# A graph attention layer on one core: TensorE's program without loops, adjacency loads on GpSimd's queue, three operand buffers, an operand stage without GpSimd

### What does this kernel compute?

```python
h = maximum(layernorm(x), 0)
h = einsum('ni,hif->hnf', h, W)
s1 = einsum('hnf,hf->hn', h, a1)
s2 = einsum('hnf,hf->hn', h, a2)
scores = leaky_relu(s1[:, :, None] + s2[:, None, :], 0.2)
scores = where(adj[None] > 0, scores, -9e15)
att = softmax(scores, axis=-1)
out = einsum('hnm,hmf->hnf', att, h)
return x + elu(transpose(out, (1, 0, 2)).reshape(N, H * F))
```

### What does the change do?

TensorE's and SyncE's programs of the main stage are written out for all 48 steps, with constants for the counts. The adjacency loads move from SyncE's queue to GpSimd's, together with the loads and stores of rows that were there before. A third buffer is added for operand chunks, so that a chunk is asked for when the one three before it has been used. In the operand stage VectorE takes over what GpSimd did, both scalings and both subtractions. The six mask chunks of a step come one at a time. The diff, cut to its core:

```diff
@@ the buffers
+    CHUNKS = NU // CH
+    SLOTS = 3
-        parts, ring_at = carve(arena, ring_at, (2, CH, 2, 2, 2 * FE), f16, 2)
+        parts_ring = []
+        for _ in range(SLOTS - 1):
+            chunk, ring_at = carve(arena, ring_at, (CH, 2, 2, 2 * FE), f16, 2)
+            parts_ring.append(chunk)
...
+        chunk, at4 = carve(scratch, at4, (CH, 2, 2, 2 * FE), f16, 2)
+        parts_ring.append(chunk)
@@ the operand stage
-            @block.gpsimd
-            def _(pool):
...
             @block.vector
             def _(dve):
+                def scale(u, k, which):
+                    to, by = ((e_scaled[:, k % 2], em), (f_scaled[:, k % 2], fm))[which]
+                    nc.vector.tensor_tensor(to, hx[:, bass.ds(2 * u, 2)], factor(by, u), ALU.mult).then_inc(
+                        scaled_ready[which], 1)
+
+                def take_low(u, k, which):
+                    of = (e_scaled, f_scaled)[which][:, k % 2]
+                    dve.wait_ge(high_ready[which], u + 1)
+                    nc.vector.tensor_tensor(part(k, which, 1), of, part(k, which, 0), ALU.subtract).then_inc(
+                        low[which], 1)
 
                 def rounds(i, final):
                     for k in range(PR):
                         u = PR * i + k
+                        for which in range(2):
+                            take_low(u, k, which)
                         if not (final and k >= PR - 2):
+                            for which in range(2):
+
+                                dve.wait_ge(low[which], u + 1)
+                                scale(u + 2, k, which)
@@ the main stage, SyncE
-            def step(s, with_adj, moves, with_s1, first=False):
...
+            for s in range(NS):
+                for c in range(CHUNKS):
+                    if s > 0 or c >= 2:
+                        sp.wait_ge(pair_done, PD0 + NU * s + CH * (c + 1 - SLOTS))
+                        load_parts(s & (H - 1), c, c % SLOTS)
+                    if c == 1 and s < NS - 1:
+                        if s > 0:
+                            sp.wait_ge(c_ready, C0 + CS * s)
+                        sp.wait_ge(s1_ready, 16 * (s + 1))
+                        load_s1((s + 1) & 1, (s + 1) & (H - 1), (s + 1) // H)
+                    if c == 1 and s < MOVED:
+
+                        sp.wait_ge(mask_ready, NAC * (s + 1))
+                        half = (s // H + 1) & 1
+                        transpose_mask(nc.sync, slice(half * NU, (half + 1) * NU),
+                                       bass.ts(s & (BT - 1), P)).then_inc(tile_moved, 16)
@@ VectorE
-            MASK_AT = {6: (0, 1), 12: (2,), 14: (3,), 20: (4,), 22: (5,)}
+            MASK_AT = {8: (0,), 10: (1,), 12: (2,), 14: (3,), 18: (4,), 20: (5,)}
@@ TensorE
-                pairs(0, range(FIRST, UG))
-                with pe.Fori(1, G - 1) as g:
-                    pairs(g, range(UG))
-                pairs(G - 1, range(UG - LAST))
...
+                for k in range(FIRST, NU - LAST):
+                    wait_for(s, k)
+                    for e in range(2):
+                        for t in range(BT):
+                            last = products(k, e, t, False)
+                    last.then_inc(pair_done, 1)
...
-            with pe.Fori(0, NS // 2) as i:
-                for odd in range(2):
-                    step(2 * i + odd)
+            for s in range(NS):
+                step(s)
@@ GpSimd
+            def load_adjacency(s, c):
+
+                if s > 0 or c >= 2:
+                    pool.wait_ge(mask_ready, NAC + NAC * s + c - 1)
+                tile = s + BT + 1
+                pool.dma_start(adj_in[:, c % 2], adj_tiles[tile // 2, tile % 2, :, c * AC:(c + 1) * AC]).then_inc(
+                    adj_ready[c % 2], 16)
...
+            for s in range(NS):
+                for c in range(NAC):
+                    if s < MASKED:
+                        load_adjacency(s, c)
+                    if c == 2 and s % H == 1 and s > H:
+                        load_rows(s // H)
+                if s % H == 0 and s > 0:
+                    store_rows(s // H - 1)
+            store_rows(NB - 1)
```

More of the change, by code:

```diff
@@ L129, in gat_kernel @@
         e_scaled, at3 = carve(scratch, 0, (2, 2, H, FE), f32, 4)
-        f_scaled, at3 = carve(scratch, at3, (3, 2, H, FE), f32, 4)
+        f_scaled, at3 = carve(scratch, at3, (2, 2, H, FE), f32, 4)
         staged = [None] * 3
@@ L591, in gat_kernel @@
         s1_ready = sem("s1_ready")
-        parts_ready = [sem(f"parts_ready{j}") for j in range(2)]
+        parts_ready = [sem(f"parts_ready{j}") for j in range(SLOTS)]
         def load_s1(slot, head, block):
@@ L600, in load_parts @@
         def load_parts(head, chunk, slot):
-            nc.sync.dma_start(parts[:, slot].rearrange("p u e x c -> p u (e x c)"),
+            nc.sync.dma_start(parts_ring[slot].rearrange("p u e x c -> p u (e x c)"),
                               parts_dram[bass.ds(head, 1), bass.ds(CH * chunk, CH)].rearrange(
@@ L613, in gat_kernel @@
             high_ready = [sem3("e_high"), sem3("f_high")]
-            e_low = sem3("e_low")
-            f_low = [sem3("f_low_first"), sem3("f_low_second")]
+            low = [sem3("e_low"), sem3("f_low")]
             parts_stored = [sem3(f"parts_stored{k}") for k in range(3)]
@@ L625, in part @@
                 return staged[k % 3][:, :, :, which, low * FE:(low + 1) * FE].rearrange("p h e f -> p e h f")
-            def take_low(engine, k, which):
-                of = f_scaled[:, k % 3] if which else e_scaled[:, k % 2]
-                return engine.tensor_tensor(part(k, which, 1), of, part(k, which, 0), ALU.subtract)
-            @block.gpsimd
-            def _(pool):
[L633 to L658, removed]
@@ L660, in _ @@
             @block.vector
             def _(dve):
-                def scale(u, k):
-                    nc.vector.tensor_tensor(e_scaled[:, k % 2], hx[:, bass.ds(2 * u, 2)], factor(em, u),
-                                            ALU.mult).then_inc(scaled_ready[0], 1)
+                def scale(u, k, which):
+                    to, by = ((e_scaled[:, k % 2], em), (f_scaled[:, k % 2], fm))[which]
+                    nc.vector.tensor_tensor(to, hx[:, bass.ds(2 * u, 2)], factor(by, u), ALU.mult).then_inc(
+                        scaled_ready[which], 1)
@@ L668, in rounds @@
                         u = PR * i + k
[L669 to L673, removed]
-                        if not (final and k >= PR - 2):
[L676 to L680, removed]
+                        for which in range(2):
+                            take_low(u, k, which)
+                        if not (final and k >= PR - 2):
+                            for which in range(2):
+                                dve.wait_ge(low[which], u + 1)
+                                scale(u + 2, k, which)
+                for u in range(2):
+                    for which in range(2):
+                        scale(u, u, which)
                 with dve.Fori(0, PR_N - 1) as i:
@@ L693, in _ @@
                         act.wait_ge(parts_stored[k % 3], 16 * (PR // 3 * i + k // 3 + 1))
-                        for which, of in ((1, f_scaled[:, k % 3]), (0, e_scaled[:, k % 2])):
+                        for which, of in ((0, e_scaled[:, k % 2]), (1, f_scaled[:, k % 2])):
                             act.wait_ge(scaled_ready[which], u + 1)
@@ L702, in _ @@
                         u = PR * i + k
[L703 to L706, removed]
+                        for which in range(2):
+                            sp.wait_ge(low[which], u + 1)
+                            own(nc.sync, "sp")
                         sp.dma_start(parts_dram[:, bass.ds(u, 1)].rearrange("h u p c -> p (h u) c"),
@@ L996, in _ @@
             pe.wait_ge(fill_ready, 3)
-            def step(s):
[L999 to L1022, removed]
-                        last.then_inc(pair_done, 1)
@@ new lines, in wait_for, with products @@
+            def wait_for(s, k):
+                if k % CH == 0:
+                    c = k // CH
+                    pe.wait_ge(parts_ready[c % SLOTS], 16 * (CHUNKS // SLOTS * s + c // SLOTS + 1))
+                pe.wait_ge(b_ready, NU * s + k + 1)
+                if k % 2 == 0:
+                    pe.wait_ge(c_ready, C0 + CS * s + k // 2 + 1)
+            def products(k, e, t, stop):
+                for which, of in enumerate((b8, c8)):
+                    last = nc.tensor.matmul(
+                        bank[t][:, which * HALF:(which + 1) * HALF], of[:, k % RING, t * P:(t + 1) * P, e],
+                        parts_ring[k // CH % SLOTS][:, k % CH, e, which, :], start=False,
+                        stop=stop and which == 1, skip_group_check=True)
+                return last
@@ L1026, in step, with empty_rows @@
+            def empty_rows(s, t):
+                if t % 2 == 0:
+                    pe.wait_ge(acc_read, TP * s + t // 2 + 1)
+                nc.tensor.matmul(
```

(58 more changed lines are left out.)

### What does the profiler show before the change?

The page is one execution under the profiler, slowest core; times in us unless marked ns, Lnnn a source line. Parts: engine busy times, 40 slices in busy tenths (PEclk is TensorE's granted clock), DMA queues, the critical chain, the costliest instruction groups (busy, mean ns, idle before and its releaser), DMA issues.

```text
span 2934.8 us, 100400 instructions
## 1 busy us (share of the span) xinstructions
PE 2491.7 (85%) x38226; PEld 2365.8 (81%) x38226; DVE 2336.8 (80%) x3347; ACT 2232.4 (76%) x2221; POOL 180.1 (6%) x144
## 2 busy tenths in 40 slices
PE   7995009989889888988988988988888898999997
PEld 4553009889889888988988988988888898999997
DVE  4444988889878878887988987988887898888887
ACT  3332349879878779788887986978887888898985
POOL 1222750000000000000000000000000000000000
PEclk9998559999999999999999999999999999999999
DMA  5654565455546545446555565554564555242222
GB/s 169 195 181 124 181 229 163 149 147 153 152 142 209 141 139 168 135 136 210 151 147 146 150 176 165 164 150 139 153 192 135 154 162 137 79 139 82 82 76 74
DMA packets 389992, 438.44 MB, mean 149 GB/s; under 512 B 164720, under 2 KB 337136, under 8 KB 389616
## 3 DMA queue, kind: packets, MB, share of 16 engines
q1 hardware_dynamic: 382704, 407.22, 47.4%
q0 software_dynamic: 6912, 25.17, 2.3%
HBM read 356.25 MB, written 38.34 MB: 134 GB/s over the span
## 4 chain that ended last, share of the span: by engine, by line
PE 51%; DVE 9%; issue 9%; ACT 7%; DMA 6%; DVEq 2%; SPq 1%; ACTq 0%; POOL 0%; POOLq 0%
PE psum L1011 50%; ACT arena L824 7%; DMA arena<-parts_dram 5%; DVE arena L870 2%; DVE arena L876 2%; DVE arena L855 2%; DMA arena<-mask 1%; DVE scratch L902 1%; DVE mask L183 1%; PE psum L1033 1%; DVEq L870 1%; DVE scratch L914 1%; DVE scratch L895 0%; SPq L785 0%; ACTq L824 0%
## 5 line engine op out<-in xcount | busy, mean ns | idle before, releaser
L1011 PE MATMUL psum<-arena 128*128 128x130 f16 x36864 | 2244.0, 223 | 111.6 <-DMA arena<-parts_dram 82.3
L1011 PEld LDWEIGHTS psum<-arena 128*128 128x128 fp8e5 x36864 | 2215.5, 99 | 123.3 <-issue 121.6
L824 ACT ACTIVATE arena<-arena,neg_s 128x1024 int8 (+1 forms) x1968 | 2057.9, 1138 | 192.2 <-DVE arena L876 178.8
L870 DVE SCALAR_TENSOR_TENSOR arena<-arena,pattern 128x512 int32<-128x512 int32 x1152 | 834.9, 747 | 386.1 <-PE psum L1011 356.6
L876 DVE SCALAR_TENSOR_TENSOR arena<-arena 128x1024 int32<-128x1024 int32 x576 | 701.5, 1218 | 0.0
L1033 PE MATMUL psum<-em,tiny 128*128 x384 | 94.5, 246 | 287.3 <-DVE arena L876 191.9
L1033 PEld LDWEIGHTS psum<-em,tiny 128*128 128x128 bf16 x384 | 42.8, 111 | 296.9 <-issue 296.9
L855 DVE TENSOR_SCALAR arena<-arena,neg_s 128x1024 uint8 (+1 forms) x336 | 251.9, 750 | 0.0
L468 PE MATMUL psum<-scratch 128*128 128x512 f32 x384 | 208.3, 634 | 0.0
L831 ACT ACTIVATE scratch<-scratch,zero_col 128x512 f32<-128x512 f32 x48 | 34.6, 722 | 224.6 <-DVE scratch L925 224.6
L183 DVE TENSOR_SCALAR mask<-adj_bytes 128x1024 uint8<-128x1024 int32 x285 | 189.3, 682 | 12.9 <-DMA arena<-mask 10.8
(11 more groups left out here) (78 smaller groups left out, 577.4 us busy)
## 6 DMA issues: line engine op xcount, KB each, us to landing
arena<-parts_dram SPq DMA_DIRECT2D x288, 520.0 KB, 4.9
adj_bytes<-in_adj SPq DMA_DIRECT2D x285, 512.0 KB, 4.0
arena<-s1t_dram SPq DMA_DIRECT2D x48, 512.0 KB, 4.5
parts_dram<-scratch SPq DMA_DIRECT2D x16, 1040.0 KB, 5.0
scratch<-in_x SPq DMA_DIRECT2D x24, 512.0 KB, 5.4
scratch<-in_x POOLq DMA_DIRECT2D x24, 512.0 KB, 6.3
out<-scratch POOLq DMA_DIRECT2D x24, 512.0 KB, 8.0
parts_dram<-adj_bytes SPq DMA_DIRECT2D x8, 1040.0 KB, 4.8
```

The lines of the kernel that those rows point to most:

```text
L824: nc.scalar.activation(cmps[:, k % CRING, :, e], s1b[:, bass.ds(s & 1, 1), :].rearrange("p a n -> p (a n)"), ACT.Sign, bias=neg_s2[:, 2 * ...
L870: nc.vector.scalar_tensor_tensor(out=b32[:, k % RING, :], in0=cmp32[:, k % CRING, :], scalar=pattern32[:, bass.ds(k * H + (s & (H - 1)), 1 ...
L1011: last = nc.tensor.matmul(bank[t][:, which * HALF:(which + 1) * HALF], of[:, k % RING, t * P:(t + 1) * P, e], parts[:, k // CH, k % CH, e, ...
```

### How long did it take before?

| | |
|---|---|
| median of 3 runs | 2947.62 us (2946.25 to 2951.64) |
| the profiled execution: its time, its span | 2936.34 us, 2934.8 us |
| TensorE, products busy | 2491.7 us (85%) |
| VectorE busy | 2336.8 us (80%) |
| ScalarE busy | 2232.4 us (76%) |
| GpSimd busy | 180.1 us (6%) |
| mean granted clock of TensorE | 0.933 |

### What was expected?

The prediction took TensorE's work, about 91 us for two steps, as the floor. Savings of 175, 20 and 10 us, 205 in all, from 2947.6 gave 2743; it predicted 2745 us, range 2685 to 2835.

### Did it help?

Faster: a run takes 9.9% less time than it did.

The kernel takes 2660.20 us (median of 4 runs, 2646.05 to 2660.92), the kernel before 2949.63 us beside it: a ratio of 0.9007, with an interval of 0.8975 to 0.904. That is 289 us less; the forecast range began at 2685.

A forecast was written before the change was run, and what follows sets the result against it.

The forecast's parts named there:

- what would come back: Main stage: part of the removed stops returns as waits for VectorE's masks; two masked steps 95 us, not 91, saving 175 us.
- the operand stage: Before the main stage: VectorE alone takes 5.1 us a pair of tiles against 5.55, saving 10 us over 24 pairs.
- a turn's price: Main stage: TensorE stops 5.2 us at each turn of its loop, 104.3 us in 20 places; without a loop these go.
- the steps without masks: Main stage: two steps without masks fall from 95.94 to 91.5 us, saving 20 us.
- the operands: Main stage: chunks asked for three ahead, behind no adjacency wait, land in time; TensorE had waited 71.6 us from 800 us on.
- The other side: Main stage: late adjacency chunks hold VectorE 1.1 us at each of 234 masks, 257 us; ends near 3000 us; slower 0.04.

### Why was the prediction right in its direction and too small in its size?

**The main cause.** TensorE's loop is what the change was worth most for. With its main stage alone written out the kernel before went from 2942.7 to 2743.6 us, and with the loop alone put back the changed kernel went from 2660.2 to 2859.1: 199 us both ways, of the 289 measured, and 8.6 us for each of 23 turns. A loop of four steps, with 11 turns, took 2750.2, so the cost goes with the number of turns, and not with the waits on registers that a loop needs.

**What a turn is.** TensorE stops at the first instruction of the loop's body, and in 18 of the 23 stops of the kernel before the profile names nothing that released it; the other five, put down to VectorE, are no longer than those (5.3 to 5.4 us against 3.7 to 6.0). What comes before the end of each is a packet of instructions over the DMA engines. In a quiet stop of 4.0 us one landed 1.3 us into the stop, and TensorE went on 2.7 us after that. In a stop of 8.2 us, with a transposing DMA and an operand chunk under way on the same engines, the last one landed only 5.4 us into the stop, and TensorE went on 2.8 us after that. Holding that DMA until the turn was over brought the stops of the kernel with the loop put back from 7.6 to 8.8 us in the masked steps to 3.9 to 4.7, and the kernel from 2859.1 to 2787.8 us. The Trainium skill, in "Runtime: NRT & Kernel Launch", section "Instruction fetch mechanics", says that a taken branch to a place outside the instructions at hand has to wait for a DMA of them; the traces agree, with stops of 3.6 to 8.8 us.

**Step that failed: what would come back.** The prediction put two masked steps at 95 us where they took 104.00, and not at the 91 of TensorE's own work, with the reason that VectorE is busy for 88 of them and would stop TensorE again; that made 175 of its 205 us. They take 90.89, of which TensorE's products are 90.12 and VectorE's work 87.58: next to nothing came back. With 90.89 for 95 the sum gives 80 us more, 2663 us. That this is so near the measured 2660.20 is partly chance, since the operand stage gave 18 us more than its term and five longer steps, told of below, took 51 us that the sum didn't have. The 39 masked steps together went from 2051 us (from 436.05 to 2487.52) to 1824 (from 408.59 to 2232.47), 228 us less. VectorE, with 3 us to spare in two steps, doesn't stop TensorE here once nothing throws the order out: TensorE waits for VectorE's masks for 29.1 us in the whole stage. TensorE's stops had held VectorE more than VectorE held TensorE: from 800 us on VectorE waited 305.0 us for TensorE in the kernel before, 146.8 with the loop alone taken away, 109.4 in the changed kernel, and 284.0 in that with the loop alone put back.

**Read too low beside it: a turn's price.** The prediction read 5.2 us of idle at a turn (104.3 us in 20 turns) and took that for what a turn costs; its sum went by windows and didn't use the figure. It left out what follows each stop: the granted clock is 0.50 for the next groups of products, 1.07 us where they take 0.63 at 1.00. Taken away alone, a turn brought 8.6 us by the medians. In the traces it brought 8.2: 5.3 of idle, 2.4 of product time, and 0.4 in other waits.

**Right: the steps without masks.** 95.94 us for two were forecast to fall to 91.5, in all by 20 us; they take 90.89, and the stretch from the end of the masked steps to the end of the span fell from 447.3 to 426.5 us.

**Mis-sized: the operand stage.** The forecast was that VectorE alone, without GpSimd's slow scalings, takes 5.1 us for a pair of tiles in place of 5.55, 10 us in all. The mechanism held; it was 28 us. A pass of 1.25 us starts every 1.15 us, since successive passes overlap, so that a pair takes 4.60 us, which makes 23 us over 24 pairs; and the first subtraction begins 4.6 us after the first scaling where it began 10.9 after it, behind GpSimd's late first scaling. VectorE's subtractions had taken 2961 ns in the median beside GpSimd, and 1227 at best. The Trainium skill, in "SBUF — State Buffer", section "SBUF: two separate sides", says that a GpSimd operation that reads SBUF and a VectorE operation with two inputs from SBUF lock each other out of a port pair; the stretching agrees with that.

**Right in kind: the operands.** The forecast was that they land in time when each chunk is asked for as soon as the one three before it is used, behind no wait for the adjacency. They had been late since SyncE asked for them behind a wait for a mask chunk and an adjacency load. With the adjacency loads (and the places of the mask chunks) put back there, TensorE waited for operands for 64.8 us again and the kernel took 2706.9 us, 47 more than 2660.2. The third buffer was not what helped: with two the kernel took 2640.8 us. So of 289 us some 199 go to the loop, 28 to the operand stage by the traces, and about 47 to the queue of the adjacency; about 15 are left, no more than the spread of the changed kernel's own four runs (2646.05 to 2660.92). That SyncE's program was written out too wasn't tried by itself.

**The other side didn't come.** Adjacency chunks on GpSimd's queue were feared to land so late that VectorE stands 257 us for them. They landed 4.5 us after issue in the median, and VectorE waited 14.6 us for them in the whole main stage.

### What carries over to other kernels?

Where a group at the head of a loop's body shows idle time that the profile puts down to "issue", count the turns: write the body out, or put more steps into it, and price a turn by the whole difference between a step with a turn and an undisturbed one, the slow clock behind it included, not by the idle time in the row. A loop alone is no sign of it: VectorE and ScalarE still loop over the steps in the changed kernel, and such idle time of theirs is 0.3 us for VectorE in the whole main stage and none for ScalarE. If the loop has to stay, keep large DMAs away from the moment of the turn. And where a tight engine's busy share suggests that a gain will come back as waits, look first at whether its own idle time was caused by the stops that go away: here VectorE's idle time was waiting for TensorE.

### What did the runs show of the hardware that wasn't expected?

A program without loops isn't free of such stops. In the changed kernel five steps, the first of all and the second of each of four later blocks of rows, took 50.1 to 62.0 us instead of 45.45, 51 us in all. Of these 18.9 us are three stops in the middle of straight code (2.2, 11.2 and 5.4 us) for which the profile names nothing that ended them; 7.4 are a wait for operands, about 11 are waits for VectorE, and the rest are products at the lower clock. The longest of the three stops, and the DMA engines from 1572.4 to 1586 us:

```profile
1572.40 1.14 PE L955 MATMUL psum<-arena 128*128 128x130 f16 x17 [0.39 <-DVE arena L823]
1584.75 12.32 PE L955 MATMUL psum<-arena 128*128 128x130 f16 x175 [11.21 <-issue]
```

```profile
DMA  9999899999999998999899989989924786387956
...
q1 hardware_dynamic: 1391, 0.37, 64.2%
q0 software_dynamic: 317, 1.17, 52.3%
q8 instruction: 1, 0.02, 1.0%
...
arena<-mask SPq DMA_TRANSPOSE x1, 25.4
```

The engines are full with a transposition that takes 25.4 us to land (7.0 us in the median with the transposition held until after the turns, 4.6 at best) and with stores of rows and adjacency chunks on GpSimd's queue, and one packet of instructions comes through in 13.6 us: it starts 7.6 us after TensorE stopped and lands 1.5 us before TensorE goes on. In the other two stops, too, such a packet lands 1.4 us before the end. That full DMA engines are what made these packets late is read from the trace; no run took those transfers out of the way. With two operand buffers the same straight code ran without such a stop.
